# A state-space layer with a mixture of experts on one core: expert numbers packed four to a word, a reordered drain, and all sixteen shared units behind the expert groups

## The chip, the cores and the metric

One Trainium2 chip, of which the kernel uses 1 core. The metric is the device time of one execution in microseconds, as a median of several runs. TensorE, VectorE (DVE), ScalarE (ACT), GpSimd (POOL) and SyncE (SP, which only issues DMAs here) run their own instruction streams and meet through semaphores.

## What is computed

32 sequences of 256 tokens, 128 numbers each, pass two layers in float32. Each adds the norm of its result to its input; the shapes below are the reference's.

```python
x = x + _layernorm(_L0_attn_ref(_layernorm(x), ...))   # state-space layer
x = x + _layernorm(_L0_ffn_ref(_layernorm(x), ...))    # experts

# state-space layer: D_INNER 256, D_STATE 16
x_inner, z = jnp.split(x @ W_in.T, 2, axis=-1)
x_conv = silu(_depthwise_causal_conv(x_inner, w_conv, b_conv))
delta, Bm, Cm = jnp.split(x_conv @ W_x.T, [D_INNER, D_INNER + D_STATE], axis=-1)
delta = jax.nn.softplus(delta @ W_dt.T + b_dt)
# per token: state = exp(delta * A) * state + B * x;  y = sum(state * C) + x * D
return (y * silu(z)) @ W_out.T

# experts: 32 experts, 4 chosen per token, H 128, shared width 512
scores = softmax(flat @ router_w.T + router_bias)
topk_scores, topk_idx = jax.lax.top_k(scores, 4)       # made to sum to 1
h = silu(flat @ gate_w[e].T) * (flat @ up_w[e].T)
out = sum over the 4 picks of topk_score * (h @ down_w[e].T)
out = out + silu(flat @ sgate_w.T) * (flat @ sup_w.T) @ sdown_w.T
```

## The kernel before

The 8192 tokens are 16 units of 512, each 4 tiles of 128. The program is two blocks with a barrier of all engines between them.

The first block (lines 292 to 1218) is the scan. Every engine has a function `body(u)` that writes out, by hand, in which order its pieces of several units follow each other, so that a unit's projection, scan, output and second norm are spread over four bodies. VectorE multiplies and scans 16 chunks per unit (`chunk`, L982 to L997), ScalarE makes the decays, POOL multiplies states by C (`times_c`), TensorE sums them (`sum_states`, L510). Behind the last body each engine has a list of its own for the last units: the drain (TensorE L640 to L650, ScalarE L850 to L858, VectorE L1196 to L1218). In it `gate`, `out_proj`, `copy_out`, `out_moments`, `rstd`, `out_norm`, `last_residual`, `x2_moments`, `norm2`, `transposed2`, `copy_xn2T`, `logits`, `evict_logits` (which also waits until the store of the unit before has landed, L1030), `pick` and `mark` follow each other for unit 15.

Routing is done in three parts, of units 0 to 5, 6 to 11 and 12 to 15, by `route` on VectorE (L1088), in bodies 8 and 14 and at the end of the drain. It works out, for each pick, a row of a list in which tokens are sorted by expert, each expert's share filled up to whole tiles of 128 (IDX), and for each tile its expert (tei, one number per tile). SyncE stores these numbers to `te_scratch`. POOL then scatters the normalised tokens of a unit by 16 indirect DMAs (`scatter_rows`, L128) out of one of two stage buffers, which SyncE or ScalarE loads (`load_stage`, L124; it waits until the unit two before is scattered). Units 0 to 9 are scattered in the first block (`SCATTERED_IN_SCAN` = 10), the last two of them behind the last body. SyncE loads the weights of the second block as soon as the last `sum_states` is done (L392 to L397), the kept logits LG at L399, and the stages of units 10 and 11 at L403, as the last things that it does.

The second block has three kinds of work on TensorE. A shared unit is four chunks (`shared_hidden`, L1396: two products of 512 columns each) and `shared_down` (L1407). An expert group is four tiles of sorted tokens, 88 groups in all (32, 32 and 24 by part): `tokens_T` transposes them, `gate_up` (L1428) multiplies each tile by its own expert's gate and up weights, `hidden_T` transposes the result of the group before, `down` (L1452) multiplies that of two groups before. The expert's number must be in a register of TensorE's sequencer, since it is part of the weight's address: after each of the four products of `gate_up` one number of the next group is loaded from `te_scratch` (`expert`, L1390). Three shared units (`EARLY`, 13 to 15) run before group 0, the other thirteen behind the last group.

ScalarE applies silu (`gates`, L1500) and copies the transposed tiles out of PSUM (`tokens`, `hidden_T`); it asks for stages of units 12 to 15 at groups 0, 6, 12 and 18 (L1555). VectorE multiplies (`group_hidden`, L1601) and copies the output out (`output`), which SyncE stores. POOL scatters units 10 to 15 and then gathers each unit's picked rows (`gather`, L1372, 16 indirect DMAs of 128 rows a unit, two buffers). The gather of a part's first unit waits until all groups of the part are stored. VectorE weighs and adds the four picks of unit v in four successive groups from `add_group(v)` on, or chunks from `add_chunk(v)` on (`add_pick`, L1637), in the midst of its in-order stream: if the rows have not landed, everything behind waits. Units are then finished in batches of four (moments, norm, residual, store).

## Time and profile before

| | us |
|---|---|
| median of 3 runs | 1737.75 (1736.33 to 1739.74) |
| the profiled execution | 1739.21 |
| its span | 1737.4 |

| stretch | us | what |
|---|---|---|
| first block, bodies | 0 to about 1089 | scan, VectorE busiest |
| drain and barrier | to 1165 | last unit, last routing, two scatters |
| three early shared units | 1165 to 1199 | TensorE |
| 88 groups | 1199 to 1585 | TensorE |
| thirteen shared units, end | to 1737.4 | TensorE, then norms and stores |

| engine | busy us (share) |
|---|---|
| TensorE matmul | 1483.8 (85%) |
| VectorE | 1317.2 (76%) |
| POOL | 1170.7 (67%) |
| ScalarE | 876.3 (50%) |

A record of the profile has a start and a duration; for TensorE the ends are modelled and overlap the next start, so the distance between starts tells what an instruction costs. A name with a q behind it (SPq, POOLq, PEldq) is the engine's sequencer: register loads, waits, DMA issues. "Idle before, ended by" names the event that came last.

### The profile page before, as it was taken

The numbers are of one execution on the slowest core, as the hardware profiler recorded it, in microseconds if no ns is written. First come the engines' busy times: TensorE is split into PE (matmuls) and PEld (weight loads), VectorE is DVE, ScalarE is ACT, GpSimd is POOL, SyncE is SP. The second block draws the span as 40 slices with busy tenths as digits, with TensorE's granted clock in tenths as the row PEclk, the third lists the DMA queues.
The fourth block names the chain that finished last, engine by engine and source line by source line (L and its number), as shares of the span: only waits on it lengthen the run. The fifth ranks groups of instructions, "written<-read, shape, count | busy, mean of one in ns | idle before, by whom it ended". The sixth has DMA issues, their size and how long they took to land. (4 is left out here: it accounts for less than half of the span.)

```text
span 1737.4 us, 18955 instructions
## 1 busy us (share of the span) xinstructions
PE 1483.8 (85%) x5560; PEld 789.4 (45%) x5560; DVE 1317.2 (76%) x1915; ACT 876.3 (50%) x1574; POOL 1170.7 (67%) x764
## 2 busy tenths in 40 slices
PE   3589888988998889988998877429999799999996
PEld 1234344434434344433433333206677576766664
DVE  4699999999999999999999999432433354445676
ACT  1666577557657457657647443102344243433445
POOL 0276676667767568989998869767560776377771
PEclk8799999999999899999999889759999899999998
DMA  6133324323332314422322212643664566564332
GB/s 173 50 127 120 118 88 134 124 90 125 111 129 88 109 59 156 154 90 93 104 95 99 89 65 85 246 114 93 178 177 132 139 179 170 147 185 121 85 103 77
DMA packets 172066, 209.30 MB, mean 120 GB/s; under 512 B 17760, under 2 KB 136800, under 8 KB 163424
## 3 DMA queue, kind: packets, MB, share of 16 engines
q1 hardware_dynamic: 151888, 170.57, 31.1%
q0 software_dynamic: 16384, 33.59, 6.6%
q10 hardware_dynamic: 3696, 3.93, 0.7%
q8 instruction: 49, 0.80, 0.2%
q14 instruction: 49, 0.40, 0.1%
HBM read 130.96 MB, written 77.07 MB: 120 GB/s over the span
## 5 line engine op out<-in xcount | busy, mean ns | idle before, releaser
L890 POOL TENSOR_TENSOR ARENA<-ARENA 128x2048 f32<-128x2048 f32 x128 | 580.1, 4532 | 204.5 <-DVE ARENA L996 203.3
L996 DVE TENSOR_TENSOR_SCAN ARENA<-ARENA,RB 128x1024 f32<-128x1024 f32 x256 | 585.4, 2287 | 9.5 <-DVE RB L990 0.7
L516 PE MATMUL Y<-ARENA,idf 128*128 128x512 f32 x1024 | 503.4, 615 | 10.1 <-POOL ARENA L890 10.0
L785 ACT ACTIVATE ARENA<-dl,Aneg 128x510 f32<-128x510 f32 x512 | 337.3, 710 | 226.8 <-DVE ARENA L996 225.7
L1382 POOL DMA_INDIRECT rows<-ys_scratch,IDX x256 | 244.9, 957 | 152.8 <-issue 81.4
L134 POOL DMA_INDIRECT xs_scratch<-stage,IDX x256 | 252.5, 986 | 95.5 <-issue 70.3
L990 DVE TENSOR_TENSOR RB<-xc,RB 128x1024 f32<-128x1024 f32 x256 | 309.5, 1209 | 7.0 <-PE RB L497 6.9
L516 PEld LDWEIGHTS Y<-ARENA,idf 128*128 128x128 f32 x1024 | 197.8, 197 | 189.2 <-issue 149.4
L497 PE MATMUL RB<-bcs,selb 96*128 96x512 bf16 x512 | 159.1, 393 | 105.4 <-DVE ARENA L996 101.5
L1435 PE MATMUL PGU<-ARENA,xgT 128*128 x704 | 207.0, 406 | 5.0 <-issue 2.4
L1606 DVE TENSOR_TENSOR hg<-sg,PGU 128x512 f32<-128x512 f32 x88 | 60.5, 687 | 153.1 <-ACT sg L1503 149.0
L497 PEld LDWEIGHTS RB<-bcs,selb 96*128 96x128 bf16 x512 | 39.9, 99 | 281.1 <-DVE ARENA L996 199.0
L1503 ACT ACTIVATE sg<-PGU 128x512 f32<-128x512 f32 x88 | 52.7, 599 | 221.3 <-PE PGU L1435 221.3
L1435 PEld LDWEIGHTS PGU<-ARENA,xgT 128*128 128x128 f32 x704 | 109.3, 189 | 77.2 <-issue 70.3
L1625 DVE COPY yo<-PY 128x512 f32<-128x512 f32 x88 | 60.8, 691 | 45.5 <-PE PY L1457 45.5
L1402 PE MATMUL PGU<-xT,ARENA 128*128 128x512 f32 x128 | 67.7, 611 | 31.2 <-DMA xT<-xn2T_scratch 30.6
L1457 PE MATMUL PY<-ARENA,hgT 128*128 x704 | 93.8, 277 | 0.0
L1617 DVE TENSOR_TENSOR hsb<-sg,PGU 128x512 f32<-128x512 f32 x64 | 43.5, 681 | 64.5 <-PE PGU L1404 50.5
L1457 PEld LDWEIGHTS PY<-ARENA,hgT 128*128 128x128 f32 x704 | 86.5, 193 | 0.5 <-issue 0.5
L1498 ACT ACTIVATE sg<-PGU 128x512 f32<-128x512 f32 x64 | 38.0, 595 | 92.3 <-PE PGU L1402 91.1
L880 POOL TENSOR_TENSOR dl<-drel,dtmp 128x512 f32<-128x512 f32 x32 | 40.7, 1272 | 40.4 <-ACT dtmp L772 40.4
L1404 PE MATMUL PGU<-xT,ARENA 128*128 128x512 f32 x128 | 66.7, 603 | 0.0
(162 smaller groups left out, 1782.8 us busy)
## 6 DMA issues: line engine op xcount, KB each, us to landing
ARENA<-c_scratch SPq DMA_DIRECT2D x64, 1024.0 KB, 4.7
xs_scratch<-zrow SPq DMA_DIRECT2D x88, 256.0 KB, 6.8
xg<-xs_scratch SPq DMA_DIRECT2D x88, 256.0 KB, 3.3
ys_scratch<-yo SPq DMA_DIRECT2D x88, 256.0 KB
xn_scratch<-xn SPq DMA_DIRECT2D x16, 256.0 KB, 2.4
xn2T_scratch<-xn2T SPq DMA_DIRECT2D x16, 256.0 KB, 2.0
xs_scratch<-stage,IDX POOLq DMA_INDIRECT x256, 2.3
ARENA<-in_gate_upT SPq DMA_DIRECT2D x1, 4096.0 KB, 13.5
```

Of the source, the lines that this page charges most:

```text
L134: pool.indirect_dma_start(xs_dram[PART_OF[v]], bass.IndirectOffsetOnAxis(ap=IDX[:, at:at + 1], axis=0), stage[v % 2][:, n // TOPK, :], Non ...
L497: t = pe.matmul(RB[k % 2][:, i * UT:(i + 1) * UT], selb[:, k // NH * NP2 + i, :], bcs[:, u % 2, :], start=True, stop=True)
L516: t = pe.matmul(Y[h][:], idf[:], state[k % H_RING][:, i * UT:(i + 1) * UT], start=False, stop=p == NPAIR - 1 and i == NP2 - 1)
L785: t = act.activation(a[:, i, :, 1:SEQ], dl[:, u % 2, h, :, 1:SEQ], ACT.Exp, scale=Aneg[:, h, n:n + 1])
L890: pool.tensor_tensor(state_pair[p % (H_RING // NH)], state_pair[p % (H_RING // NH)], Cq[n % CQ_RING][:, at_c:at_c + CW].unsqueeze(1).to_br ...
L990: dve.tensor_tensor(both, xc[:, u % 2, h, :].unsqueeze(1).to_broadcast([P, NP2, UT]), both, ALU.mult).then_inc(s_bx, 1)
L996: dve.tensor_tensor_scan(state[k % H_RING], decay[k % A_RING], RB[k % 2][:], 0.0, ALU.mult, ALU.add).then_inc(s_scan, 1)
L1382: pool.indirect_dma_start(rows[v % 2][:, n // TOPK, n % TOPK, :], None, ys_dram[q], bass.IndirectOffsetOnAxis(ap=IDX[:, at:at + 1], axis=0 ...
L1402: pe.matmul(PGU[step % 2][:, 0:UT], sgw[:, mm * P:(mm + 1) * P], xT[n % 2][:], start=True, stop=True).then_inc(s_gu, 1)
L1404: pe.matmul(PGU[step % 2][:, UT:2 * UT], suw[:, mm * P:(mm + 1) * P], xT[n % 2][:], start=True, stop=True).then_inc(s_gu, 1)
L1435: t = pe.matmul(PGU[step % 2][:, j * 2 * P:(j + 1) * 2 * P], xgT[g % 2][:, j * P:(j + 1) * P], WGU[:, bass.ds(es[j], 1), :].rearrange("p e ...
L1457: t = pe.matmul(PY[o % 2][:, j * DM:(j + 1) * DM], hgT[g % 2][:, j * P:(j + 1) * P], WD[:, bass.ds(es[j], 1), :].rearrange("p e c -> p (e ...
```

## The change

Routing now makes one word per group: the comparison runs over four tiles in a row of the partition, each number is limited to 31 and multiplied by a power of two (`field`, set at the start), and the four are added. TensorE loads one word a group, behind the second of four products, and takes each weight's column out of it by a shift and a mask. In the drain TensorE does both last sums first and the output projection ahead of the logits of unit 14; the weights of the second block are loaded from ScalarE's queue, behind the copy of unit 14 and ahead of `copy_out` of unit 15. One unit fewer is scattered in the first block, and the loads of the next two stages move to the second block, behind two turned units and ahead of the first groups. No shared unit runs ahead of the groups, all sixteen behind. Stages of units 11 to 15 are asked for at groups 5, 11, 17, 23 and 29. Picks of units 0 to 7 are added from groups 42, 47, 53, 59, 64, 70, 76 and 81 on, those of 8 to 15 in the shared chunks.

```diff
-SCATTERED_IN_SCAN = 10
-EARLY = (13, 14, 15)
+SCATTERED_IN_SCAN = 9
+EARLY = ()
-ADDED_IN_GROUPS = 9
+ADDED_IN_GROUPS = 8
+FIELD, FIELD_BITS = 7, 5
...
-    te_dram = nc.dram_tensor("te_scratch", (ALL_GROUPS * GT + GT,), I32, kind="Internal").ap()
+    te_dram = nc.dram_tensor("te_scratch", (ALL_GROUPS,), I32, kind="Internal").ap()
...
@@ first block, SyncE
-                        sp.dma_start(te_dram[FIRST_GROUP[q] * GT:FIRST_GROUP[q] * GT + PART_TILES[q]].rearrange("(p o) -> p o", o=1),
-                                     tei[0:PART_TILES[q], :]).then_inc(s_teo, 16)
+                        sp.dma_start(te_dram[FIRST_GROUP[q]:FIRST_GROUP[q] + GROUPS[q]].rearrange("(p o) -> p o", o=1),
+                                     tei[0:GROUPS[q], :]).then_inc(s_teo, 16)
...
-                    if n == UNITS:
-                        sp.wait_ge(s_sum, UNITS * NCH)
-                        sp.dma_start(WGU, gate_upT).then_inc(s_ew, 16)
-                        sp.dma_start(WD, downT).then_inc(s_ew, 16)
-                        for dst, src in ((sgw, sgateT), (suw, supT), (sdw, sdownT.rearrange("(m p) d -> p m d", p=P))):
-                            sp.dma_start(dst, src).then_inc(s_sw, 16)
...
-                for v in (SCATTERED_IN_SCAN, SCATTERED_IN_SCAN + 1):
-                    load_stage(sp, v)
...
@@ first block, TensorE, after the last body
                 sum_states(UNITS - 1, 13)
+                sum_states(UNITS - 1, 14)
+                sum_states(UNITS - 1, 15)
                 transposed2(UNITS - 2)
-                sum_states(UNITS - 1, 14)
+                out_proj(UNITS - 1)
                 logits(UNITS - 2)
-                sum_states(UNITS - 1, 15)
-                out_proj(UNITS - 1)
                 transposed2(UNITS - 1)
                 logits(UNITS - 1)
...
@@ first block, ScalarE, after the last body
                 copy_xn2T(UNITS - 2)
+                act.wait_ge(s_sum, UNITS * NCH)
+                for dst, src in ((sgw, sgateT), (suw, supT), (sdw, sdownT.rearrange("(m p) d -> p m d", p=P))):
+                    act.dma_start(dst, src).then_inc(s_sw, 16)
+                act.dma_start(WGU, gate_upT).then_inc(s_ew, 16)
+                act.dma_start(WD, downT).then_inc(s_ew, 16)
                 copy_out(UNITS - 1)
...
@@ first block, VectorE, route
-                    dve.tensor_tensor(before[:], ends[:], gf[:].to_broadcast([P, NE]), ALU.is_le)
+                    before = prod[:].rearrange("p k j e -> p (k j e)")[:, 0:GT * NE].rearrange("p (t e) -> p t e", t=GT)
+                    dve.tensor_tensor(before, ends[:].unsqueeze(1).to_broadcast([P, GT, NE]),
+                                      gf[:].unsqueeze(2).to_broadcast([P, GT, NE]), ALU.is_le)
                     step(dve.tensor_tensor(base[:], ends[:], cntf[:], ALU.subtract))
-                    dve.tensor_reduce(tef[:], before[:], AX.X, ALU.add)
+                    dve.tensor_reduce(tef[:], before, AX.X, ALU.add)
                     step(dve.tensor_tensor(upto, upto, base[:].unsqueeze(2).to_broadcast([P, NE, T]), ALU.add))
+                    step(dve.scalar_tensor_tensor(out=tef[:], in0=tef[:], scalar=float(NE - 1), in1=field[:],
+                                                  op0=ALU.min, op1=ALU.mult))
+                    step(dve.tensor_reduce(tep[:], tef[:], AX.X, ALU.add))
                     if q > 0:
                         dve.wait_ge(s_teo, 16 * q)
-                    dve.tensor_scalar(tei[:], tef[:], float(NE - 1), None, ALU.min).then_inc(s_te, 1)
+                    dve.tensor_copy(tei[:], tep[:]).then_inc(s_te, 1)
...
-                return 35 + 6 * v - (1 if PART_OF[v] else 0)
+                return 42 + 57 * v // 10
...
-                return 1 if v == ADDED_IN_GROUPS else 8 + 15 * (v - ADDED_IN_GROUPS - 1) // 2
+                return 1 + 15 * (v - ADDED_IN_GROUPS) // 2
...
@@ second block, SyncE
                 for n in range(2):
                     load_turned(n)
+                for v in (SCATTERED_IN_SCAN, SCATTERED_IN_SCAN + 1):
+                    load_stage(sp, v)
                 for g in range(NX):
                     load(g)
...
@@ second block, TensorE
-                def expert(g, j):
-                    at = g * GT + j
+                def experts(g):
+
+                    most = (NE - 1) * sum(1 << FIELD + FIELD_BITS * j for j in range(GT))
                     return nc.values_load_multi_w_load_instructions(
-                        te_dram[at:at + 1].unsqueeze(0), engines=[mybir.EngineType.PE], min_val=0,
...
+                        te_dram[g:g + 1].unsqueeze(0), engines=[mybir.EngineType.PE], min_val=0,
...
+                def column(packed, j, width):
+
+                    shift = FIELD + FIELD_BITS * j - width.bit_length() + 1
+                    moved = packed >> shift if shift > 0 else packed << -shift
+                    return moved & (NE - 1) * width
...
-                                      WGU[:, bass.ds(es[j], 1), :].rearrange("p e c -> p (e c)"),
+                                      WGU.rearrange("p e c -> p (e c)")[:, bass.ds(column(es, j, 2 * P), 2 * P)],
                                       start=True, stop=True)
                         if j % 2:
                             t.then_inc(s_gu, 1)
-                        if g + 1 < ALL_GROUPS:
-                            after.append(expert(g + 1, j))
+                        if j == 1 and g + 1 < ALL_GROUPS:
+                            after = experts(g + 1)
...
-                                      WD[:, bass.ds(es[j], 1), :].rearrange("p e c -> p (e c)"),
+                                      WD.rearrange("p e c -> p (e c)")[:, bass.ds(column(es, j, DM), DM)],
...
                     tokens_T(g + 1)
-                    if g == 0:
-                        shared_down(NEARLY - 1)
-                    else:
+                    if g >= 1:
                         hidden_T(g - 1)
...
@@ second block, ScalarE
-                        if g == 6 * i:
+                        if g == 6 * i + 5:
                             load_stage(act, v)
```

## Rows read from the trace of the kernel before

**Rows 1.** Stretches of the run: busy us of each engine, granted clock, DMA share, GB/s.

```profile
150.00:1000.00 850.00, 763.60 (x2181) 338.79 (x2181) 824.03 (x861) 534.29 (x957) 647.87 (x300) 0.96 0.32 108
...
1170.00:1180.00 10.00, 10.00 (x20) 4.06 (x19) 2.98 (x5) 4.26 (x6) 7.66 (x8) 0.80 0.41 121
...
1200.00:1300.00 100.00, 97.14 (x566) 69.76 (x566) 35.26 (x52) 38.13 (x68) 63.31 (x67) 1.00 0.60 170
```

**Rows 2.** Timeline of VectorE in the drain: start, us, engine, line, operation.

```profile
1105.04 0.69 DVE L1006 TENSOR_TENSOR yg<-sz,Y 128x512 f32<-128x512 f32 x1 [1.92 <-PE Y L516]
...
1127.42 0.29 DVE L1032 TENSOR_TENSOR lgs<-PB,rbias 128x128 f32<-128x128 f32 x1 [10.57 <-DMA lg_scratch<-lgs]
...
1143.37 0.24 DVE L1127 CAST IDX<-incl 128x64 uint32<-128x64 f32 x1
```

**Rows 3.** Timeline of POOL around the change of block.

```profile
1136.91 1.09 POOL L134 DMA_INDIRECT xs_scratch<-stage,IDX  x1 [0.30 <-issue]
...
1157.24 0.96 POOL L134 DMA_INDIRECT xs_scratch<-stage,IDX  x1 [0.30 <-issue]
```

**Rows 4.** The block boundary by its source line: sequencer steps, ns, first and last start.

```profile
L147 POOLq DRAIN  x1: 21737/21737/21737, 1143.1 to 1143.1; - x1
```

**Rows 5.** Timeline of SyncE at the start of the second block.

```profile
1165.05 0.81 SPq L1349 DMA_DIRECT2D xT<-xn2T_scratch  x2
1165.96 2.20 SPq L1339 DMA_DIRECT2D xg<-xs_scratch  x4
```

**Rows 6.** Timeline of TensorE, groups 1 and 2.

```profile
1207.58 1.89 PE L1435 MATMUL PGU<-ARENA,xgT 128*128 x8
...
1210.73 0.69 PE L1435 MATMUL PGU<-ARENA,xgT 128*128 x2 [0.39 <-ACT xgT L1513]
```

**Rows 7.** The expert numbers by tile: loads on the sequencer of PE, ns min/median/max.

```profile
L1392 PEldq TENSOR_LOAD <-te_scratch x352: 471/481/1175, 1194.6 to 1577.4; - x176
```

**Rows 8.** Timeline of TensorE: a steady group, the stall, the last group.

```profile
1349.45 2.31 PE L1435 MATMUL PGU<-ARENA,xgT 128*128 x8
...
1360.06 0.63 PE L1425 MATMUL PXT<-idf,xg 128*128 128x128 f32 x4
1372.02 1.12 PE L1449 MATMUL PHT<-idf,hg 128*128 128x128 f32 x4 [11.34 <-DVE hg L1606]
...
1579.84 1.89 PE L1435 MATMUL PGU<-ARENA,xgT 128*128 x8
1581.57 0.60 PE L1449 MATMUL PHT<-idf,hg 128*128 128x128 f32 x4
1582.00 1.06 PE L1457 MATMUL PY<-ARENA,hgT 128*128 x8
```

**Rows 9.** Timeline of VectorE and POOL around the first pick.

```profile
1349.26 0.97 POOL L1382 DMA_INDIRECT rows<-ys_scratch,IDX  x1 [44.33 <-DMA ys_scratch<-yo]
...
1353.72 0.69 DVE L1625 COPY yo<-PY 128x512 f32<-128x512 f32 x1 [0.54 <-PE PY L1457]
...
1370.50 1.02 DVE L1647 TENSOR_SCALAR SH<-rows,WT 128x128 f32<-128x128 f32 x4 [16.09 <-DMA rows<-ys_scratch,IDX]
```

**Rows 10.** Groups of the page: line engine op, count, busy us, mean ns, idle before.

```profile
L1382 POOL DMA_INDIRECT rows<-ys_scratch,IDX x256 | 244.9, 957 | 152.8 <-issue 81.4
L134 POOL DMA_INDIRECT xs_scratch<-stage,IDX x256 | 252.5, 986 | 95.5 <-issue 70.3
```

**Rows 11.** DMAs of the page: KB each, median us from issue to landing.

```profile
xg<-xs_scratch SPq DMA_DIRECT2D x88, 256.0 KB, 3.3
```

**Rows 12.** Waits of all engines: us in total, times, longest.

```profile
POOL xs_scratch L134 <- DMA stage<-xn_scratch: 17.7, 4, 5.5
```

**Rows 13.** Chain of work that ended last: start, us, what (shared units).

```profile
1637.35 3.57 PE PY L1414 x32
1647.79 3.57 PE PY L1414 x32
...
1719.66 3.85 PE PY L1414 x32
```

## What the change will do to the time

> **What bounds the kernel now.** I read the busy shares by stretch first, then a timeline where a stage hands over. There are three stages. In the scan VectorE is busy 824 of 850 us, so only what it executes costs time there [rows 1]. Then comes a drain: a serial chain over all engines for the last unit and the last routing, up to the last IDX at 1143.6 [rows 2]. The second block starts at 1165.05 [rows 5]: what held it was POOL, whose last two scattered units end at 1138.0 and 1158.2 and whose drain instruction ends at 1143.1 + 21.7 = 1164.8 [rows 3, 4]. In the third stage TensorE is busy 97 of 100 us [rows 1]; every us of its queue counts.
>
> Within that stage a group should be compared with a group that loads no expert number. The last group is one: its four gate/up products take 1579.84 to 1581.57 = 1.73 us, its transposes 0.43, its down products 0.90 [rows 8]. Its record says 1.89, with a tail that overlaps the next. Group 1, before which the sequencer could run ahead behind a shared unit, has the same 1.89 though it loads [rows 6]; a steady group has 2.31 [rows 8]. From group 2 (1210.73) to group 87 (1579.84) are 369.1 us; without the 11.3 us stall they are 357.8 / 85 = 4.21 us each [rows 6, 8]. Column-bound it would be 1.73 + 0.43 + 0.43 + 0.90 = 3.49. The missing 0.72 sits among the gate/up products, where the four register loads stand, at 0.48 us each, one after another: 1.92 us on a sequencer that has 1.73 us of array work to hide them behind [rows 7].
>
> **The change part by part.** All sums are made against the profiled execution: span 1737.4, its own time 1739.2, the median 1737.75, so I add 0.35 to a span for the median.
>
> *Routing on VectorE.* The comparison and reduction widen from 32 to 128 elements and three small steps are added, per part. Two of three routings stand in the VectorE-bound scan. No row shows the new steps; the nearest, a 64-element cast, takes 0.24 [rows 2]. Three such plus widening: about 0.7 each, 2 x 0.7 = +1.4 (bounds 0.6 to 3). The third routing is covered by POOL, below.
>
> *Drain.* The two last sums go ahead of a transpose that waits for a normalisation, so the second gate, now 1105.04, moves to about 1098 [rows 2]. ScalarE issues five weight loads between copying and the output copy: with some 0.5 us an issue [rows 5] that takes 2.7 us, and behind it stand the copy, the norms and all that VectorE makes of them. Net gain about 4.5 us. The evict of the last logits waited 10.57 us for a store queued behind 6.8 MB of weights on SP's queue [rows 2]; with the weights on another queue I take most of it off (about 6.5), so IDX would be ready near 1133. Were nothing of that wait to go, it is 1139. Neither is the end.
> The Trainium skill (DMA: Bandwidth & Descriptors, on arbitration) says that a DMA engine takes turns between the queues that it has work for, a packet at a time; by it the store slips through. Its table of tips adds that spreading issues over engines brings no bandwidth. By either, the block starts when POOL lets it, so the sum stands.
>
> *Block start.* One unit fewer is scattered: POOL's last scatter starts at 1136.91, not 1157.24 [rows 3]. Drain end minus last start was 1164.8 - 1157.2 = 7.6; kept, the block starts at 1144.7 plus 0.1. The cover over the drain chain is then 5 to 11 us. Bound below: the drain may end sooner, with a landing of 3.3 us [rows 11], 1140.9; above: VectorE or a store is late, 1149. I take **-20.3**.
>
> *Lead-in.* Before, 45.7 us lay between block start (1165.05) and group 2 (1210.73) [rows 5, 6]: twelve shared chunks and two groups. Now the groups stand first and nothing covers their start. SP issues two turned units (0.81), two stages and then the first group, 0.55 each [rows 5]: issued at 1.9, landing 3.3 [rows 11], 5.5 with the queue before it. Transposes and copy at half clock (the granted clock is still 0.80 at 5 to 15 us into the block [rows 1]): 7.5. Group 0 at half clock, 3.5 + 0.9, with its activation and the next copy: 13.6. Group 1 then takes the 3.15 that starts 1207.58 and 1210.73 show [rows 6]: 16.8 (bounds 13 to 22). **-28.9**; the twelve chunks come back below.
>
> *Groups.* One load of 0.48 per group behind 1.73 us of array work; address arithmetic grows from three or four register operations to four or five, which I cost at nothing: the down products carry such arithmetic and run at column rate, 0.90 [rows 8]. The next limit is the loop through ScalarE, 3.15 [rows 6], under 3.49. So 85 x 3.49 = 296.7. If only half the 0.72 goes, +31.
>
> *Picks.* Before, the first pick stood at group 35, its rows landed 16.1 us after VectorE was ready, and TensorE lost 11.3 [rows 8, 9]. Now it is at group 42, but the start is 20 us earlier, a group 17% shorter, and POOL has a unit more to scatter. POOL: from 1149 (first stage landed) 7 x 16 x 1.26 = 141.5 [rows 10], if no stage is late (before, 17.7 us of that [rows 12]; the loads are now asked for at groups 5, 11, ... and land 7 or more us before they are needed). So gathers start at 1290.5, no longer held by group 31's store. First issue to landing is 1370.5 - 1349.3 = 21.2 [rows 9], the pace 16 x 1.27 = 20.4 at most [rows 10]. With group 2 at 1161.5, VectorE is ready for pick 42 at 1305.0 (4.3 after the group starts: it was 1354.4 - 1349.45 = 5.0 [rows 8, 9], less the 0.72), rows land at 1311.7: 6.7 late. TensorE can run 5.0 us on without it (6.3 before, at the longer group) and resumes 1.5 after: 3.2 us lost. Picks 47, 64 and 81, set tighter than 20 us apart, lose about 2 more each, and the long sum of weights in group 8 about 1. Together **9 us** (bounds 0 to 17) in place of 11.3. Groups: 296.7 + 9 - 369.1 = **-63.4**.
>
> *Shared units last.* From group 87 to the end were 157.6 us [rows 8]. Three more units at 1647.79 - 1637.35 = 10.44 [rows 13]: **+31.3**. The picks in this stage, 7.5 chunks = 19.6 apart, ask a little more than POOL's 19.9 to 20.4; that stage already holds some 2.7 us of such loss and I keep it (0 to 6).
>
> Sum: 1.4 - 20.3 - 28.9 - 63.4 + 31.3 = -79.9: span 1657.5, median with the 0.35 about **1658** (-4.6%).
>
> **Rivals.**
> (a) *Gathers later.* If stages or landings hold POOL as before (17.7 us [rows 12]), every pick is late until the schedule catches up: about +15, 1673. For it: ScalarE asks for each stage only at its group. Against: the times above leave 7 us.
> (b) *The loads were not the limit, or only in part.* A gap could be the arithmetic, or a wait that the trace hides: pitch 3.8 to 4.2, 1685 to 1719. Against: group 1 at 1.73 [rows 6] has the same arithmetic and loads, hidden. The Trainium skill (same page, latency table) puts a register load at a floor of about 600 ns and says compilers unroll four times to amortise it; if four loads together cost hardly more than one, packing would save little, which is this rival. The trace has 481 ns for each of 352 [rows 7].
> (c) *POOL's drain doesn't shorten* and the block starts after 1155: +10, partly given back because groups and gathers move together: 1668.
> (d) *Less loss:* picks cost nothing, drain ends at 1140.9, lead-in 14: 1642.
> (e) *Slower than before:* the unpacking (shift and mask, before each of eight products a group) is executed one operation at a time on the sequencer. To eat 80 us it must make a group 4.4 us, i.e. add over 0.11 us to each of eight products beyond what 3.49 hides; at 0.25 each with the load, a group is near 5 and the time 1790. Against: the down products hide theirs [rows 8].
>
> **How the numbers follow.** Forecast (1649 to 1667) 0.60; (a) 0.12; (b) 0.10; (c) 0.05; (d) 0.10; (e) 0.03. The range leaves out (e), most of (b) and the far end of (d): 1641 to 1677. Under 0.2% a measurement can't tell from no change; (e) gives slower 0.03, the upper end of (b) with a further loss gives same 0.01, the rest faster 0.96.
>
> **What would show it.** Right: 88 register loads; gate/up records near 1.9; group starts 3.5 apart; POOL's drain ending near 1145 with VectorE done by 1140; the wait for the lg store gone; short TensorE stalls at groups 42 and 47; no 11 us stall. Wrong: gaps inside the gate/up products (b); POOL waiting for stage (a); ScalarE held at a weight issue, or VectorE's IDX after 1145 (c).

## The result and the profile after

The changed kernel takes 1680.01 us (1678.24 to 1681.8, 4 runs) where the kernel before, on the same chip, takes 1738.74 (1736.33 to 1740.43): a ratio of 0.966 [0.965, 0.968], 58.7 us less. Forecast were 1658 and a range of 1641 to 1677: the direction came out, the time lies 3 us above the range. The profiled execution has a span of 1679.7.

Cut at the same four points as the prediction (start of the second block, start of group 2, start of group 87, end), the two spans compare so:

| stretch | before | after | difference | forecast |
|---|---|---|---|---|
| start of the run to the second block | 1165.05 | 1144.92 | -20.1 | -18.9 |
| to group 2 | 45.7 | 18.2 | -27.5 | -28.9 |
| group 2 to group 87 | 369.1 | 328.5 | -40.6 | -63.4 |
| group 87 to the end | 157.6 | 188.1 | +30.6 | +31.3 |
| sum | 1737.4 | 1679.7 | -57.7 | -79.9 |

Three of four stretches came within 1.4 us. Nearly the whole miss, 22.8 us, lies in the groups.

The drain, on VectorE's timeline (start, us, engine, line, operation, idle time before and its releaser), answers to [rows 2]:

```profile
1100.95 0.69 DVE L1005 TENSOR_TENSOR yg<-sz,Y 128x512 f32<-128x512 f32 x1 [1.98 <-PE Y L510]
...
1119.34 0.29 DVE L1031 TENSOR_TENSOR lgs<-PB,rbias 128x128 f32<-128x128 f32 x1 [4.79 <-DMA lg_scratch<-lgs]
...
1135.89 0.24 DVE L1131 CAST IDX<-incl 128x64 uint32<-128x64 f32 x1
```

The second gate is 4.1 us earlier, the wait for the logits' store 4.8 instead of 10.6, IDX is ready 7.5 us earlier. None of that sets the start of the block. POOL's timeline and the rows of the boundary's source line, which answer to [rows 3, 4], then SyncE's first issue, which answers to [rows 5]:

```profile
1138.39 0.95 POOL L135 DMA_INDIRECT xs_scratch<-stage,IDX  x1 [0.30 <-issue]
```

```profile
L148 POOLq DRAIN  x1: 20418/20418/20418, 1124.2 to 1124.2; - x1
```

```profile
1144.92 0.81 SPq L1355 DMA_DIRECT2D xT<-xn2T_scratch  x2
```

POOL's drain instruction ends at 1124.2 + 20.4 = 1144.6, 8.5 us behind VectorE's IDX, and the block starts 0.3 later: POOL is still what holds it. It ends 6.2 us behind the start of the last scatter (1138.39), where before it was 7.6.

Windows of the block's start and of its steady part (stretch, busy us and count of TensorE, weight load, VectorE, ScalarE, POOL, granted clock, DMA share, GB/s) answer to [rows 1]:

```profile
1150.00:1160.00 10.00, 6.25 (x19) 4.70 (x20) 0.69 (x1) 3.07 (x4) 7.66 (x8) 0.59 0.61 173
1160.00:1170.00 10.00, 9.18 (x55) 7.19 (x54) 2.06 (x3) 3.77 (x8) 7.66 (x8) 1.00 0.40 120
1300.00:1400.00 100.00, 96.28 (x617) 80.77 (x617) 49.49 (x111) 40.43 (x78) 72.27 (x76) 1.00 0.69 185
```

With the groups first, TensorE starts its third stage idle and near half clock (0.59 is close to the lower of its two levels, 1.2 of 2.4 GHz) and is at full clock in the next window. The lead-in is 18.2 us, forecast 16.8. TensorE's timeline at group 2, at a steady group and at the last one, answers to [rows 6, 8]:

```profile
1163.11 1.13 PE L1451 MATMUL PGU<-ARENA,xgT 128*128 x4 [0.57 <-ACT xgT L1529]
1164.42 1.13 PE L1451 MATMUL PGU<-ARENA,xgT 128*128 x4 [0.18 <-issue]
...
1186.62 2.15 PE L1451 MATMUL PGU<-ARENA,xgT 128*128 x8
1188.61 0.60 PE L1440 MATMUL PXT<-idf,xg 128*128 128x128 f32 x4
1189.05 0.60 PE L1465 MATMUL PHT<-idf,hg 128*128 128x128 f32 x4
1189.48 1.06 PE L1474 MATMUL PY<-ARENA,hgT 128*128 x8
...
1491.57 1.89 PE L1451 MATMUL PGU<-ARENA,xgT 128*128 x8
1493.30 0.60 PE L1465 MATMUL PHT<-idf,hg 128*128 128x128 f32 x4
```

The steady gate/up record is 2.15 long: shorter than the 2.31 of before [rows 8], not the 1.89 of the last group, which loads nothing. Everything behind it takes no longer than in the last group: it runs at column rate, the pace of the array itself. The weight-load side of the same group shows where the 0.26 is: between the fourth and the fifth of its eight halves, which is behind the second product, where the word of the next group is loaded.

```profile
1186.51 0.73 PEld L1451 LDWEIGHTS PGU<-ARENA,xgT 128*128 128x128 f32 x4
1187.64 0.73 PEld L1451 LDWEIGHTS PGU<-ARENA,xgT 128*128 128x128 f32 x4 [0.40 <-issue]
```

The sequencer's steps by source line: the load (answers to [rows 7]; ns min/median/max), then the arithmetic of the gate/up products (L1451) and of the down products (L1474).

```profile
L1401 PEldq TENSOR_LOAD <-te_scratch x88: 470/490/954, 1151.8 to 1487.9; - x88
```

```profile
L1451 PEldq ALU_OP  x704: 36/36/42, 1153.6 to 1492.2; - x176
...
L1451 PEldq FUSED_REGOPS  x352: 37/37/42, 1153.8 to 1492.3; - x176
...
L1474 PEldq ALU_OP  x616: 32/36/36, 1165.0 to 1498.6; - x154
L1474 PEldq FUSED_REGOPS  x352: 46/46/51, 1165.1 to 1498.7; - x176
```

The loads are a quarter as many, as meant. But before, each product had one fused step for its address (median 46 ns at the gate/up line, 55 at the down line). Now it has a shorter fused step and, beside it, shift and mask one by one: 704 + 616 steps for 88 groups, 15 a group, 15 x 36 ns = 0.54 us a group that were not there.

The distance between group starts (the pitch, read from ScalarE's gate activations, one a group) is mostly 3.73 to 4.0; the lower end is the 3.49 of the array's own work and this gap of 0.26. Five groups, 5, 11, 17, 23 and 29, at which ScalarE asks for a stage, take 3.98 to 4.25, and group 10 takes 5.39 (about 1.5 lost where VectorE makes its long sum of weights; the forecast had 1). The mean is 3.86, the median 3.83. No pick stalls anywhere: a group at 3.86 gives POOL the time that one of 3.49 would not have. POOL, by the groups of the page, answers to [rows 10]:

```profile
L1390 POOL DMA_INDIRECT rows<-ys_scratch,IDX x256 | 245.0, 957 | 93.9 <-issue 77.4
L135 POOL DMA_INDIRECT xs_scratch<-stage,IDX x256 | 250.3, 978 | 85.6 <-issue 69.7
```

and, by the waits, POOL's own idle time ahead of the gathers is now in part for buffers that VectorE has not yet added up (in total, times, longest):

```profile
POOL rows L1390 <- DVE SH L1665: 16.2, 9, 3.7
```

The shared units, whose down products answer to [rows 13], keep their pitch:

```profile
1622.61 3.73 PE L1429 MATMUL PY<-ARENA,hsb 128*128 128x128 f32 x32
1633.05 3.73 PE L1429 MATMUL PY<-ARENA,hsb 128*128 128x128 f32 x32
```

10.44 again, and the stretch takes 188.1 us where 157.6 + 31.3 = 188.9 was forecast.

### The profile page after: what moved, and what is told of

It is laid out like the page before. It is cut to its first block and busy times, and to the rows that moved or that the text cites. A ratio compares the mean times of both kernels' runs of the same rounds, so it can differ in the third digit from the quotient of the medians.

```text
span 1679.7 us, 20019 instructions
## 1 busy us (share of the span) xinstructions
PE 1454.5 (87%) x5560; PEld 807.4 (48%) x5560; DVE 1318.1 (78%) x1925; ACT 867.0 (52%) x1574; POOL 1168.9 (70%) x764
## 5 line engine op out<-in xcount | busy, mean ns | idle before, releaser
L510 PE MATMUL Y<-ARENA,idf 128*128 128x512 f32 x1024 | 509.7, 622 | 14.0 <-POOL ARENA L889 13.9
L1451 PE MATMUL PGU<-ARENA,xgT 128*128 x704 | 190.9, 395 | 10.7 <-issue 4.9
L491 PEld LDWEIGHTS RB<-bcs,selb 96*128 96x128 bf16 x512 | 40.6, 100 | 277.4 <-DVE ARENA L995 197.8
L1451 PEld LDWEIGHTS PGU<-ARENA,xgT 128*128 128x128 f32 x704 | 120.4, 191 | 55.7 <-issue 45.7
L1474 PE MATMUL PY<-ARENA,hgT 128*128 x704 | 93.2, 275 | 0.0
L1474 PEld LDWEIGHTS PY<-ARENA,hgT 128*128 128x128 f32 x704 | 85.8, 192 | 0.6 <-issue 0.5
L1440 PE MATMUL PXT<-idf,xg 128*128 128x128 f32 x352 | 53.7, 276 | 22.7 <-DMA xg<-xs_scratch 22.7
L1417 PE MATMUL PGU<-xT,ARENA 128*128 128x512 f32 x128 | 65.5, 593 | 0.3 <-DVE hsb L1633 0.3
```

The lines of the kernel that those rows point to most:

```text
L491: t = pe.matmul(RB[k % 2][:, i * UT:(i + 1) * UT], selb[:, k // NH * NP2 + i, :], bcs[:, u % 2, :], start=True, stop=True)
L510: t = pe.matmul(Y[h][:], idf[:], state[k % H_RING][:, i * UT:(i + 1) * UT], start=False, stop=p == NPAIR - 1 and i == NP2 - 1)
L1417: pe.matmul(PGU[step % 2][:, 0:UT], sgw[:, mm * P:(mm + 1) * P], xT[n % 2][:], start=True, stop=True).then_inc(s_gu, 1)
L1440: t = pe.transpose(PXT[:, j * P:(j + 1) * P], xg[g % NX][:, j, :], idf[:])
L1451: t = pe.matmul(PGU[step % 2][:, j * 2 * P:(j + 1) * 2 * P], xgT[g % 2][:, j * P:(j + 1) * P], WGU.rearrange("p e c -> p (e c)")[:, bass.d ...
L1474: t = pe.matmul(PY[o % 2][:, j * DM:(j + 1) * DM], hgT[g % 2][:, j * P:(j + 1) * P], WD.rearrange("p e c -> p (e c)")[:, bass.ds(column(es ...
```

## The experiments

After the result the theory is: the 0.37 us by which a group is longer than 3.49 belongs to TensorE's sequencer, to the load and the unfused arithmetic together. Rivals: the load alone; the arithmetic alone; something else in the new order. The comparison runs of e1 to e4 have the kernel before at 1741.93; those of e5 to e8 at 1742.69; of e9 to e11 at 1739.01; of e12 at 1740.24; of e13 and e14 at 1743.31. e1 to e7 and e10 are one execution each; the executions of the kernel before, run beside e5 to e8, lie 4.5 us apart, so a few us of one run mean nothing. Pitches are from group 2 to group 87 by ScalarE's gate activations, in the profiled execution.

**e1, no load.** In `gate_up`:

```diff
-                            after = experts(g + 1)
+                            after = es
```

> The changed kernel, but TensorE loads one word in all, that of group 0, and uses its four numbers for every group; the unpacking stands. So 87 register loads are left out and most tiles meet the wrong expert's weights. The changed kernel's groups are 3.86 us apart on the mean (3.75 for those without a visible spike) against 3.49 of array work. Theory 1 (the one load, 0.49 us on the sequencer behind the second product, is not covered): groups at 3.49 to 3.55 before the first pick; the whole kernel gains 20 to 32 us, less than 85 x 0.37 if picks now come too early for POOL. Theory 2 (the unfused shift and mask, 15 steps of 36 ns a group, are what shows): groups stay at 3.75 or more and the time within 5 us of 1680. Theory 3 (both add up on one sequencer, each hides only if the other is gone): as theory 1 here.

Measured: 1664.02. Group starts are 3.49 or 3.50 apart, flat, except at six places; mean 3.61. The steps by line show that more had been taken away than the load: with one word for all groups the columns are worked out once.

```profile
L1451 PEldq ALU_OP  x8: 36/36/42, 1154.1 to 1155.2; - x8
```

What follows: load and arithmetic together are the whole residue, 3.49 is what a group takes when the array alone sets its pace, and how the two share the rest is open. Stalls appear that the changed kernel did not have: in VectorE's waits

```profile
DVE SH L1663 <- DMA rows<-ys_scratch,IDX: 37.8, 14, 5.6
```

rows that have not landed when a pick is due. From group 2 to group 87 it is 85 x 3.606 = 306.5 us; the prediction had 305.7 for a kernel whose groups are 3.49. The part behind the last group's activation takes 190.6 us, 4.4 more than in the changed kernel (186.2), so the run as a whole stays 6 us above the 1658 of the forecast.

**e2, no unpacking.** One load a group, the first tile's number used for all four tiles, so that an address is made in one fused step again:

```diff
-                                      WGU.rearrange("p e c -> p (e c)")[:, bass.ds(column(es, j, 2 * P), 2 * P)],
+                                      WGU[:, bass.ds(es, 1), :].rearrange("p e c -> p (e c)"),
```

(and the same for `WD`).

> The changed kernel, but the word holds the number of a group's first tile alone and all four products use it: one load a group, no shift, no mask, the address arithmetic of the kernel before. Three of four tiles may meet the wrong expert's weights. Theory 1 (the load): groups stay near 3.7, about 0.1 less than now because the product behind the load has 0.07 us less arithmetic; 1668 to 1678. Theory 2 (shift and mask): 3.49 to 3.55, 1650 to 1660. Theory 3 (both on one sequencer): 3.49 to 3.6 too.

Measured: 1665.56, groups at 3.49 to 3.50, mean 3.62, 88 loads in their old place. As in e1, more was taken away than meant: four tiles with one number share one address, which is worked out once a group and not four times.

```profile
L1451 PEldq FUSED_REGOPS  x88: 46/46/51, 1153.8 to 1472.4; - x88
```

So a load with hardly any arithmetic beside it (two steps a group, 0.1 us) makes no gap. Whether it would be hidden beside the eight fused steps that the kernel before had (4 x 0.046 + 4 x 0.055 = 0.40 us a group), which is what the prediction assumed, no run shows.

**e3, the load behind the fourth product.** The changed kernel in full, one number changed:

```diff
-                        if j == 1 and g + 1 < ALL_GROUPS:
+                        if j == 3 and g + 1 < ALL_GROUPS:
```

> The changed kernel with the load behind the fourth gate/up product instead of the second: transposes follow, which need no address arithmetic. Theory 1 with a queue of instructions ahead of the array that covers about one 256-column product (0.43 us): the gap shrinks from 0.26 to 0.1 or less, groups about 3.6, 1655 to 1668. Theory 2: no change, 1680. If the load's cost doesn't depend on what stands ahead of it, no change either.

Measured: 1664.64. Nearly all groups are at 3.49 to 3.7; the median is 3.54, the mean 3.63 with the stalls and 3.56 without the two largest (4.7 and 1.4). The gap behind the fourth half is gone:

```profile
1186.46 1.60 PEld L1451 LDWEIGHTS PGU<-ARENA,xgT 128*128 128x128 f32 x8
1188.09 0.57 PEld L1440 LDWEIGHTS PXT<-idf,xg 128*128 128x128 f32 x4
```

Not a step is saved, and a group is 0.3 us shorter. Behind the fourth product come eight transposes, whose addresses are fixed, before the next one that has to be computed; that these cover the load is the reading that fits, not one that was tested by itself.

**e4, the load behind the first product** (`j == 0`).

> The changed kernel with the load behind the first gate/up product. Theory 1 with cover by what is queued: at the first product the queue holds the short down products (0.22 us each) and one of 0.43, so the cover is the same or less: groups 3.8 to 4.0, 1678 to 1692. Theory 2: no change, 1680.

Measured: 1687.23, mean pitch 3.90, most groups at 3.86 to 3.9. The gap moves with the load, now behind the second half, and is longer:

```profile
1188.51 0.30 PEld L1451 LDWEIGHTS PGU<-ARENA,xgT 128*128 128x128 f32 x2
1189.32 1.16 PEld L1451 LDWEIGHTS PGU<-ARENA,xgT 128*128 128x128 f32 x6 [0.50 <-issue]
```

**e5, packing alone** and **e6, the rest alone.** e5 is the kernel before with packed words, one load and the new address arithmetic; e6 has the drain, the order, the stages and the pick schedule of the change, with four loads a group. Cores of the two:

```diff
+                        if j == 1 and g + 1 < ALL_GROUPS:
+                            after = experts(g + 1)
...
-SCATTERED_IN_SCAN = 10
-EARLY = (13, 14, 15)
+SCATTERED_IN_SCAN = 9
+EARLY = ()
```

> The kernel before with the packing alone: one word a group, loaded behind the second product, and the wider routing; order, drain, picks and scatters as before. Theory 3 (the load and the unpacking share a sequencer that is not ahead, 0.35 us of 0.72 a group gained): groups from 4.21 to about 3.86, -30; the first pick at group 35 then waits 12 to 14 us instead of 11.3 because its rows need 25 us from group 31's end whatever the groups do, and unit 6's pick at group 70 loses about 2; 1739 - 25 = 1712 to 1718. If packing gains nothing without the new order: 1739.

> The changed kernel without the packing: four loads a group, one number per tile, the old routing; the new drain, the later picks, all shared units behind. If the parts add up: 1680 + 85 x 0.35 - 1.4 = 1708 to 1712, with no pick late; the two parts alone then give -24 and -29 of the -58. If they hang together (a rival: the pick schedule only fits short groups) the sum of the parts differs from the whole by over 8 us.

Measured: 1717.45 for e5 (-25.2), 1715.47 for e6 (-27.2); together 52.4 where the whole change takes off 58.7. e5 has groups at 3.75 and loses at the first pick, which still stands at group 35, more than before [rows 8] did:

```profile
1362.01 1.11 PE L1465 MATMUL PHT<-idf,hg 128*128 128x128 f32 x4 [12.99 <-DVE hg L1622]
```

Its group 37 is 18.8 long, group 72 another 7.4: (18.8 - 3.8) + (7.4 - 3.8) = 18.6 us lost. The kernel before loses 13.2 at the same two groups (16.8 and 4.65 long, of 4.14), so some 5.4 us of what packing gains are given back there, for a faster group only brings the pick forward against POOL. e6 keeps the pitch of before, 4.21. So packing takes 0.35 us off a group; on the new order that is 58.7 - 27.2 = 31.5 us, on the old one 25.2, and the 5.4 are nearly the whole difference.

**e7, the drain of before.** The weights back on SyncE's queue and the two last sums behind the transpose; all else as changed.

> The changed kernel with the drain of before: weights from SyncE's queue, TensorE's last sums behind the transpose. My reading: POOL's drain instruction sets the block start near 1144.8, and the chain over VectorE, 11 us earlier in the changed kernel, only fills slack. Then IDX comes back to about 1145 to 1146 and the block starts 0 to 3 us later: 1680 to 1683. Rival (the drain chain sets the start): 8 to 11 us later, 1688 to 1691.

Measured: 1680.98, against 1742.69 a ratio of 0.965, the same as the changed kernel. Here VectorE's IDX is ready at 1146.1, 10 us later than in the changed kernel. POOL's drain instruction starts at 1124.7, takes 22.2 us and ends at 1146.9, and the block starts at 1147.2, 2.3 later; the groups come out at a mean of 3.83 and the end at 1678.9. So the shorter chain of the drain is nearly all cover, as priced, and changes the time by nothing that a single run can tell. The 2.3 us have a place, though: the drain instruction ends 8.1 us behind the start of the last scatter, 7.5 in e5 and 7.6 before, but 6.2 to 6.3 in all thirteen traces with the new drain. Whether the weights' queue or TensorE's order does that was not separated.

**e8, e9, the picks elsewhere.** Both on top of e3. e8 has them later (first group of the picks 44, 50, 56, ...), e9 at times fitted to POOL's pace of some 20 us a unit:

```diff
-                return 42 + 57 * v // 10
+                return (43, 48, 54, 59, 65, 71, 76, 82)[v]
...
-                return 1 + 15 * (v - ADDED_IN_GROUPS) // 2
+                return 1 + 77 * (v - ADDED_IN_GROUPS) // 10
```

> The load behind the fourth product, and the picks of units 0 to 7 from groups 44, 50, 56, 62, 68, 73, 79 and 84 on, those of 8 to 15 from chunks 3, 10, 18, 26, 33, 41, 49 and 56 on: each behind the landing of its rows by POOL's pace of 20 us a unit. With the load moved alone TensorE lost 8 us to picks (about 2.0, 2.3, 0.4, 1.3 and 4.7 at groups 45, 50, 56, 67 and 84) and 2 more in the chunks. If these are POOL's pace: 1664.6 - 8 = 1654 to 1658. If VectorE's load from the picks itself were the cause, they stay wherever the picks stand: 1664.

> The load behind the fourth product, picks of units 0 to 7 from groups 43, 48, 54, 59, 65, 71, 76, 82, those of 8 to 15 from chunks 1, 8, 16, 24, 31, 39, 47, 54. The later picks lost 5 us in the shared chunks that they had gained in the groups: a late pick frees its row buffer late, POOL then idled 9.6 us in five places and the last rows landed late. Theory (a pick has a window of about 5.6 us from the landing of its rows to the next gather's need of the buffer): POOL's waits for the adds shrink to 4 us in all, the chunk stage goes back to 186 to 188 us and the whole to 0.950 to 0.952 of before. Rival (the loss in the chunks is VectorE's own crowding at the end): no better than 0.954.

Measured: e8 1663.79, ratio 0.954 [0.952, 0.956]; e9 1661.39, 0.955 [0.954, 0.956]. Neither reaches what its theory had (1654 to 1658 and 0.950 to 0.952). Of the five stalls that e8's text counts, e3's own trace has only two, of 0.4 and 4.7 us, so there was less to win than the 8 us. The stalls among the groups nearly vanish (mean 3.59 in both, 3.5 and 3.8 us less than e3 from group 2 to group 87), and all of it comes back behind them: from the last group's activation to the end e8 takes 191.2 us and e9 190.9, where e3 takes 186.8. Moving picks moves the loss. In e9 POOL's waits for the sums are gone, as its theory had it, and the last stretch is long all the same.

**e10, a second load** whose value is not used, behind the fourth product.

> The kernel with its one load behind the fourth product (mean group about 3.55 without pick stalls), with a second load of the same word right behind it. Theory (the array has at most about one product of 0.43 us queued when the load begins, so what exceeds that shows in full): the second load's 0.49 shows nearly whole, groups 3.95 to 4.05, and picks are no longer late; 1690 to 1700. Rival (loads overlap each other or the cover is longer): groups stay under 3.7.

Measured: 1665.15, pitch 3.67. Its trace holds 88 loads, so the second load is not in the program that ran, and the run is e3 once more. It shows how far two runs of that program lie apart: 311.5 us from group 2 to group 87 for 308.6. e14 is what it was meant to be.

**e11, the changed kernel again,** beside e9 and e10.

> The changed kernel itself beside the others, on their chip: 0.964 to 0.968 of before; its groups near 3.86.

Measured: 1677.34 (1677.02 to 1679.12), ratio 0.964 [0.963, 0.966]. e9, on the same chip, is 16 us faster, 4.5% below the kernel before. Nearly all of that is the place of the load: e3 alone has a ratio of 0.956 (one run), which e8 and e9 don't clearly beat.

**e12, one gather less,** on top of e3:

```diff
-                for v in range(UNITS):
+                for v in [v for v in range(UNITS) if v != 2]:
```

> The kernel of e3 with POOL's work cut by one unit: the gather of unit 2 is left out (16 of 368 indirect DMAs; its eight sums are still made, from unit 0's rows, which are still in that buffer). Nothing changes on TensorE, ScalarE or VectorE. In e3 POOL goes from its first scatter of the block at 1150.39 to its last gather, issued 1618.30, with nothing but issue time between: 368 x 1.265 = 465.5 of 467.9 us, and the end comes 44 us behind the last gather; the same holds in e1 and e9, which end within 3 us of it. Theory (once a group is 3.5, POOL's chain of indirect DMAs is the second bound, and the stalls at groups 45 to 84 and the long chunks are its lateness, for the eight picks in groups together some 8 us and for the chunks some 4): 20 us less on POOL leaves rows landed ahead of every pick, no group stalls, the pitch from group 2 to 87 falls from 3.63 to 3.53 to 3.56, POOL shows idle time behind VectorE's sums (waits for a buffer) again, and the time is 1649 to 1657. Rival (a stall is the pick's own work on VectorE, or the column of picks itself): nothing on VectorE is less, so the stalls at the picks stay and the time stays at 1661 to 1666.

Measured: 1659.27, ratio 0.953 [0.952, 0.955]; 5.4 us below e3's one run, between what the theory (1649 to 1657) and the rival (1661 to 1666) gave. Of the 5.7 us between the two spans 2.1 lie ahead of group 2, where the programs are alike, and 3.4 between group 2 and group 87. The stall of 4.7 us in group 83 is gone, one of 1.9 in group 49 stands at the pick of unit 1, whose gather is not moved; mean pitch 3.59; the last stretch is 186.6 us, as in e3. In e3 POOL's gathers wait for next to nothing but issue; here POOL waits for VectorE's sums again. The rows of e3 come first, from the page and from the waits:

```profile
L1390 POOL DMA_INDIRECT rows<-ys_scratch,IDX x256 | 244.9, 956 | 82.6 <-issue 82.3
```

```profile
DVE SH L1663 <- DMA rows<-ys_scratch,IDX: 17.8, 9, 6.3
```

and of e12:

```profile
DVE SH L1663 <- DMA rows<-ys_scratch,IDX: 7.9, 3, 4.6
POOL rows L1390 <- DVE SH L1665: 15.5, 5, 11.6
```

So POOL's chain is what makes rows late once a group is near 3.5: the waits show it. Its worth in time is some 3 to 5 us, not the 12 expected, for e3 loses only about 5 us at picks among the groups; and two runs of e3's program differ by 3 us in the same stretch, so the size is rough.

**e13, the load away and the arithmetic standing.**

```diff
-                            after = experts(g + 1)
+                            after = es + 1
```

> The changed kernel with no expert number loaded after group 0, and the unpacking really standing: each group's word is that of the group before plus one, in bits below the four numbers, so all groups use the experts of group 0 but every shift and mask has to be made anew (the addition goes into a register step that is there already). Theory (the load's 0.49 and the arithmetic's 0.54 fill the sequencer together, and either alone leaves 3.49): group starts 3.49 to 3.52 apart between the stalls at the picks, mean 3.59 to 3.63, time 1662 to 1666, as with the arithmetic taken away in e2. Rival (the unfused arithmetic alone makes the group long, whatever is loaded): groups stay at 3.7 or more, time over 1675.

Measured: 1664.72, ratio 0.955 [0.953, 0.957]. The steps are there this time, and the group is column-bound all the same; the last fence is TensorE's timeline:

```profile
L1451 PEldq ALU_OP  x617: 32/36/42, 1154.6 to 1471.6; - x155
L1451 PEldq FUSED_REGOPS  x439: 37/42/53, 1154.8 to 1471.7; - x147
```

```profile
1186.95 1.89 PE L1451 MATMUL PGU<-ARENA,xgT 128*128 x8
1188.68 0.60 PE L1440 MATMUL PXT<-idf,xg 128*128 128x128 f32 x4
...
1190.44 1.89 PE L1451 MATMUL PGU<-ARENA,xgT 128*128 x8
```

All of the arithmetic stands here (617 + 439 steps at this line, as many as 704 + 352) and is hidden in full, so the rival that it alone makes the group long falls. With e2 the pair reads: arithmetic without load makes no gap, a load with next to no arithmetic makes none, the two together cost 0.37 us. How much arithmetic a load can bear before the gap opens is not shown.

**e14, two loads that are both used,** on top of e3:

```diff
-                            after = experts(g + 1)
+                            after = (experts(g + 1), experts(g + 1))
```

> The kernel of e3 (load behind the fourth product, 3.49 to 3.6 a group) with the word of each group loaded twice, the first for its gate/up products and the second for its down products, so that both loads have to be made: 176 loads. Theory (loads stand one behind the other on the sequencer and what stands free of cover shows in full): e3 has little room left, so most of the second 0.49 is seen, a group takes 3.85 to 4.05, the stalls at the picks vanish as in the changed kernel, and the time is 1680 to 1698. Rival (two loads in a row overlap, or the sequencer has room to spare behind the fourth product): groups stay at 3.5 to 3.65 and the time at 1663 to 1668.

Measured: 1708.16, ratio 0.979 [0.977, 0.981]: slower than the 1680 to 1698 of the theory, and far from the rival.

```profile
L1401 PEldq TENSOR_LOAD <-te_scratch x176: 480/492/909, 1153.3 to 1516.0; - x176
```

```profile
1186.90 1.59 PEld L1451 LDWEIGHTS PGU<-ARENA,xgT 128*128 128x128 f32 x8
1189.06 0.42 PEld L1440 LDWEIGHTS PXT<-idf,xg 128*128 128x128 f32 x4 [0.56 <-issue]
```

Mean pitch 4.14: 0.58 above the 3.56 of e3 without its stalls, for a load of 0.49. Nothing of the second load is hidden, the two loads do not overlap, and e3 has no room left behind its one load. The 0.09 us beyond the load are not explained.

## Why the prediction missed

**Bound and stretches: right.** TensorE's queue in the third stage and POOL at the block's boundary were the two limits, and the boundary moved by -20.1 for -18.9. The scan part ran 1.5 longer up to POOL's last scatter (1136.91 to 1138.39) where 1.4 was forecast, but not for the reason given: e6, which has the routing of before, has 1138.48. The number was luck, and what delays the scatter is open. The drain instruction ended 6.2 behind that start where 7.6 was kept.

**Drain: right in what it says of POOL, about half right in the gain.** VectorE was done 7.5 us earlier, at 1136.1, between the 1133 and 1139 of the text, and POOL decided (e7). VectorE came to the last logits 2.3 us earlier (1114.6 for 1116.9), where the text had 4.5, and the wait for the store there fell by 5.8 (10.57 to 4.79), where it had 6.5. The store it waits for landed 14.3 us after its issue, 19.5 before; the median of all sixteen is 1.5. The Trainium skill (DMA: Bandwidth & Descriptors, on arbitration) has a DMA engine take turns between queues. The trace agrees in part: with the weights on another queue the store is faster by 5 us, but it does not slip through.

**Lead-in: right in mechanism,** 18.2 for 16.8, within 13 to 22.

**Groups: the step that failed.** The prediction put "One load of 0.48 per group behind 1.73 us of array work" and "address arithmetic grows from three or four register operations to four or five, which I cost at nothing". The size of the load was right (0.490). What failed is the price of nothing for the arithmetic, on the same sequencer as the load. The arithmetic was counted by operations and not by steps: the address had been one fused step of 46 to 55 ns, while shift and mask are steps of their own, 15 x 36 ns = 0.54 us a group. Without the load the arithmetic is hidden (e13), with hardly any arithmetic the load is (e2), both in that place are not: 3.86 us a group, 328.5 - 296.7 = 31.8 us over the forecast. Which part of the arithmetic tips it, the 15 new steps or also the eight fused ones, was not tested. The prediction's own sum had left room for this: four loads of 0.48 against 1.73 are only 0.19 us too many, and yet the whole missing 0.72 was put down to them. The text held the size of the miss, "If only half the 0.72 goes, +31", and left it outside the range, since it gave rival (b) a chance of 0.10.

That the down products run at column rate was right and proved nothing on the gate/up products: there the sequencer has to make a load as well. Group 1's 1.89, the evidence against (b), comes from a group before which, by the prediction's own words, the sequencer could run ahead; the steady groups of the changed kernel show 2.15.

**Picks: right for the kernel forecast, and absent from the real one.** The 9 us of stalls came to nothing since a group of 3.86 lets POOL keep up. e1, whose groups are 3.49, needs 306.5 us for the stretch that was forecast at 305.7, and loses time mostly where the text has it: 1.0 in group 10 and 1.9, 2.3, 0.3, 1.4 and 2.4 in groups 44, 49, 55, 66 and 83. This is why the miss is 22.8 and not 31.8, and why rival (b)'s own time for 3.8 to 4.2, from 1685 up, was too high by about that: 1657.5 + 31.8 - 9 = 1680.3, and the span is 1679.7. Longer groups and late picks don't add, one hides the other.

**Shared units last: right,** +30.6 for +31.3; in e1, with the groups that were forecast, this part is 4.4 us longer.

**Rivals.** (a), gathers later by stages: POOL waited 14.7 us for stages, but mostly for the first one (10.7 ahead of 1150.05), and no pick was late. (b) is what happened, in its first form (pitch 3.8, "in part"). (c) and (d) no. (e), the unpacking executed one operation at a time, is real as a mechanism (0.54 us of steps a group), but a group grew to 3.86 and not to the 4.4 from which it would have decided. The Trainium skill (same page, latency table) has a floor of about 600 ns for a register load; 88 of them have a median of 490 here, 352 had 481, and the measurement decides. Its remark on unrolling four times, read in (b) as loads that overlap, is not borne out by e14: two in a row cost 0.58 more than one.

**What a simple sum doesn't give.** By steps, before had 4 x 0.481 + 4 x 0.046 + 4 x 0.055 = 2.33 us a group on the sequencer, the changed kernel 0.490 + 15 x 0.036 + 4 x 0.037 + 4 x 0.046 = 1.36. That is 0.97 less, and the group got 0.35 shorter. Moving the load by two products brings another 0.3 (e3) without a step less. How far the sequencer runs ahead of the array would decide this; no row shows it, and it stays open.

## What to carry to other kernels

Where an engine's sequencer works out addresses, list its steps by source line and kind (loads, fused steps, single operations) and add their durations within one place; an operation that no longer fuses costs a step. Try a register load where the longest stretch of work with fixed addresses follows it: here, of three places, that one gave back 0.3 of the missing 0.37 us. And when one queue gets faster, work out the pick or the transfer that is late next for the speed it really reaches: a stall and a longer loop don't add.

## What the runs showed of the hardware

- Shift and mask on a register took 36 ns each as steps of their own (1320 of them), where the address of before was one fused step of 46 or 55 ns.
- A register load had a median of 0.48 to 0.50 us, however many there were (1 to 4 a group), and a second in a row wasn't hidden at all: 0.58 a group more (e14).
- With the one load behind the first, second or fourth of four products a group took 3.87, 3.83 or 3.54 us at the median (e4, the changed kernel, e3), and 3.50 with no load and all the arithmetic (e13).
- POOL's drain instruction ended 6.2 to 6.3 us behind the start of its last scatter in thirteen traces with the new drain, 7.5 to 8.1 in the three with the old one (before, e5, e7).
- Cutting 20 us from POOL's continuous chain of indirect DMAs took 3.4 us off the stretch of the groups, and VectorE's waits for gathered rows fell from 17.8 to 7.9 us (e12 against e3).
- A store of 64 KB that landed in 1.5 us at the median took 19.5 us behind the second block's weights on its own queue, and 14.3 us beside them on another.
